# Shared expert computed with its units on the partitions, ahead of the down products

### What is the reference?

```python
def ffn(hidden_states, gate_w, shared_wg, shared_wu, shared_wd, exp_wg, exp_wu, exp_wd):   # x + 0.5 * ffn(layernorm(x))
    T = B * S                                   # 8 x 256 = 2048 tokens of 256
    xf = hidden_states.reshape(T, D)
    scores = jax.nn.sigmoid(xf @ gate_w.T)      # 8 experts
    topk_w, topk_idx = jax.lax.top_k(scores, TOP_K)              # 2 of them
    topk_w = topk_w / (topk_w.sum(axis=-1, keepdims=True) + 1e-20)
    topk_w = topk_w * SCALE
    shared_out = jax.nn.silu(xf @ shared_wg.T) * (xf @ shared_wu.T) @ shared_wd.T    # 352 units
    h = jax.nn.silu(jnp.einsum('td,efd->etf', xf, exp_wg)) * jnp.einsum('td,efd->etf', xf, exp_wu)
    all_out = jnp.einsum('etf,edf->etd', h, exp_wd)              # 176 units each
    picked = all_out[topk_idx, jnp.arange(T)[:, None]]
    routed_out = (topk_w[..., None] * picked).sum(axis=1)
    return (shared_out + routed_out).reshape(B, S, D)

x = x + 0.5 * ffn(layernorm(x), ...)
x = x + attention(layernorm(x), ...)            # latent attention, 16 heads, causal
x = x + 0.5 * ffn(layernorm(x), ...)
```

### What was edited?

- `up` runs over 12 units of work, four token tiles (512 columns) by one of three chunks of the shared expert's units (128, 128, 96). The gate or up weights are the standing operand, the tokens move, so the result has the units on the partitions: 144 matmuls of 512 columns for 192 of 352 in each block.
- Silu and the product of gate and up (`gated`, `middle`) work on 128x512 tiles, 12 times for 16 of 128x352.
- The 48 transposes `ht` of a block are gone; `high_hidden` and `low_hidden` read the hidden tile from the on-chip memory instead of from the matmul banks. All down products wait for all 12 units.
- The rest of the last chunk's partitions is zeroed in the hidden buffers (two memsets per block) in place of two banks.
- The order of the weight splits changes: `qa` before `e10`, and the splits on VectorE are placed at other steps, with `e00` after the last unit instead of among the down tiles.
- The comparison tiles `cgt` and `cge` move to other memory, which nothing else uses at that time.

```diff
--- before.py
+++ after.py
@@ -38,6 +38,9 @@
 ROW = HID + 2 * NE
 SHARED_CHUNKS = [(0, P), (P, P), (2 * P, SFF - 2 * P)]
 EA, EB = P, EFF - P
+
+QUAD = 4
+NH_PARTS = NT // QUAD * len(SHARED_CHUNKS)
 
 BATCHES = [(0, 4), (4, 10), (10, 16)]
 NG = NT // 2
@@ -136,6 +139,11 @@
         tab_r = sb("tab_r", [P, NS], I32)
         pad_r = sb("pad_r", [P, NE], I32)
         own_e = sb("own_e", [P, NS, NE])
+
+        compared = ExitStack()
+        cgt = sb("cgt", [P, 6, NE, NE], c=compared)
+        cge = sb("cge", [P, 6, NE, NE], c=compared)
+        compared.close()
         xh = [sb(f"xh{i}", [P, KH, P], F32R) for i in range(2)]
         xl = [sb(f"xl{i}", [P, KH, P], F32R) for i in range(2)]
 
@@ -241,14 +249,14 @@
         yg_rot = sb("yg_rot", [P, 2 * TPS, TOPK * HID], c=spent)
         yg_kv = sb("yg_kv", [P, 2, TOPK * HID], c=spent)
         spent.close()
-        hid_a = sb("hid_a", [P, 7, SFF])
+        hid_a = sb("hid_a", [P, 2, 3, QUAD * P])
         first_raws = ExitStack()
         gs_raw = sb("gs_raw", [P, KH, NE + 2 * SFF], c=first_raws)
         wsd_raw = sb("wsd_raw", [P, 3, HID], c=first_raws)
         wqa_raw = sb("wqa_raw", [P, KH, QA], c=first_raws)
         first_raws.close()
-        hid_b = sb("hid_b", [P, NT - 7, SFF])
-        silu = sb("silu", [P, 2, SFF])
+        hid_b = sb("hid_b", [P, 2, 3, QUAD * P])
+        silu = sb("silu", [P, 2, QUAD * P])
         hth = sb("hth", [P, 2, 3, P], F32R)
         htl = sb("htl", [P, 2, 3, P], F32R)
         st6 = sb("st6", [P, 2, 6])
@@ -259,8 +267,6 @@
         nmr = sb("nmr", [P, NT])
         en = sb("en", [P, NT, NE])
         sg = sb("sg", [P, NT, NE])
-        cgt = sb("cgt", [P, 6, NE, NE])
-        cge = sb("cge", [P, 6, NE, NE])
         cnt = sb("cnt", [P, 6, NE])
         oh = sb("oh", [P, NT, TOPK, NE])
         pos = sb("pos", [P, 6, NE])
@@ -281,8 +287,12 @@
         upto = cgt_flat[:, 0:NE * NE].rearrange("p (a b) -> p a b", a=NE)
         passed = cge_flat[:, 0:NS * NE].rearrange("p (s e) -> p s e", s=NS)
 
-        def hid(t):
-            return hid_a[:, t, :] if t < 7 else hid_b[:, t - 7, :]
+        def hid(q):
+
+            return (hid_a if q < 2 else hid_b)[:, q % 2, :, :]
+
+        def hid_of(t):
+            return hid(t // QUAD)[:, :, t % QUAD * P:(t % QUAD + 1) * P]
 
         B = [ctx.enter_context(nc.psum_tensor(f"B{i}", [P, 512], F32)) for i in range(8)]
         xs_d = nc.dram_tensor("xs_d", [ROWS, ROW], F32, kind="Internal").ap()
@@ -319,7 +329,6 @@
         v_link = sem("v_link")
         v_turn = sem("v_turn")
 
-        v_zero = sem("v_zero")
         v_st = sem("v_st")
         g_pow = sem("g_pow")
         g_rs = sem("g_rs")
@@ -343,7 +352,6 @@
         v_slot = sem("v_slot")
         v_tab = sem("v_tab")
         g_sc = sem("g_sc")
-        t_ht = sem("t_ht")
         a_hh = sem("a_hh")
         v_hl = sem("v_hl")
         t_dn = sem("t_dn")
@@ -412,7 +420,7 @@
         v_ux = sem("v_ux")
 
 
-        HIGH = ["gate", "up", "sd", "e10", "qa", "e11", "e00", "e01", "wa", "wb"]
+        HIGH = ["gate", "up", "sd", "qa", "e10", "e11", "e00", "e01", "wa", "wb"]
 
         def high_done(eng, name):
             eng.wait_ge(a_wh, HIGH.index(name) + 1)
@@ -630,18 +638,21 @@
                     last = tr(bank[:, t * NE:(t + 1) * NE], turned_logits(g)[1][:, j * P:(j + 1) * P], ident[0:NE, 0:NE])
                 last.then_inc(t_l, 1)
 
-            def up(f, t):
-                T = f * NT + t
-                if t == 1:
+            def up(f, i):
+                q, c = divmod(i, len(SHARED_CHUNKS))
+                a, w = SHARED_CHUNKS[c]
+                if i == 1:
                     pe.wait_ge(a_en, (f + 1) * len(BATCHES))
-                if t >= 2:
-                    pe.wait_ge(v_h, T - 1)
-                if T == 0:
+                if i >= 2:
+                    pe.wait_ge(v_h, f * NH_PARTS + i - 1)
+                if f == 0 and i == 0:
                     low_done(pe, "up")
-                for c, bank, s_ in ((slice(NE, NE + SFF), B[t % 2], t_g), (UP, B[2 + t % 2], t_u)):
+                tokens = slice(QUAD * q, QUAD * q + QUAD)
+                for base, bank, s_ in ((NE, B[i % 2], t_g), (NE + SFF, B[2 + i % 2], t_u)):
+                    units = slice(base + a, base + a + w)
                     for k in range(KH):
-                        last = split3(mm, bank[:, 0:SFF], xh_all[f][:, t, k, :], xl_all[f][:, t, k, :],
-                                      gs_h[:, k, c], gs_l[:, k, c], k == 0, k == KH - 1)
+                        last = split3(mm, bank[0:w, :], gs_h[:, k, units], gs_l[:, k, units],
+                                      xh_all[f][:, tokens, k, :], xl_all[f][:, tokens, k, :], k == 0, k == KH - 1)
                     last.then_inc(s_, 1)
 
             def ffn(f):
@@ -666,18 +677,6 @@
                 def count():
                     pe.wait_ge(v_mems, f + 1)
                     mm(B[6][:, 0:NE], ones[:, :].bitcast(F32), members[:, :], start=True, stop=True).then_inc(t_count, 1)
-
-                HT = (4, 7)
-
-                def ht(t):
-                    pe.wait_ge(v_h, T0 + t + 1)
-                    if t >= 2:
-                        pe.wait_ge(v_hl, T0 + t - 1)
-                    elif t == 0:
-                        pe.wait_ge(v_zero, f + 1)
-                    for i, (c, w) in enumerate(SHARED_CHUNKS):
-                        last = tr(B[HT[t % 2]][0:w, i * P:(i + 1) * P], hid(t)[:, c:c + w], ident[:, :])
-                    last.then_inc(t_ht, 1)
 
                 def down(t, after):
                     pe.wait_ge(v_hl, T0 + t + 1)
@@ -709,19 +708,15 @@
                         logits(f, g - 1)
                     ranks(g)
                 logits(f, NG - 1)
-                for t in range(NT):
-                    up(f, t)
-                    ranks(NG + t)
-                    if t == 4:
+                for i in range(NH_PARTS):
+                    up(f, i)
+                    ranks(NG + i)
+                    if i == 4:
                         count()
 
                 n = DOWNS_FIRST[f]
-                ht(0)
+                pe.wait_ge(v_h, (f + 1) * NH_PARTS)
                 for t in range(n):
-                    if t + 1 < n:
-                        ht(t + 1)
-                    if t == 0:
-                        pe.wait_ge(v_h, T0 + NT)
                     down(t, t >= 2)
 
 
@@ -794,10 +789,7 @@
 
                 if n < NT:
                     pe.wait_ge(a_ry, S0 + NS)
-                    ht(n)
                     for t in range(n, NT):
-                        if t + 1 < NT:
-                            ht(t + 1)
                         down(t, True)
 
             def query_weights(c):
@@ -996,7 +988,7 @@
                 copy(xh_all[f][:, t, :, :], B[6 + t % 2][:, 0:HID].rearrange("p (k n) -> p k n", k=KH)).then_inc(a_xh, 1)
 
             def ffn(f):
-                T0, S0, R0 = f * NT, f * NS, f * len(BATCHES)
+                T0, S0, R0, H0 = f * NT, f * NS, f * len(BATCHES), f * NH_PARTS
 
                 def high_weights(name):
                     ready = {"gate": (sp_gs, 16), "up": (sp_gu, 16), "sd": (sp_sd, 48), "qa": (sp_qa, 16),
@@ -1004,7 +996,7 @@
                     act.wait_ge(*(ready[name] if name in ready else (sp_we[name], 16)))
                     if name == "wa":
 
-                        act.wait_ge(t_u, NT)
+                        act.wait_ge(t_u, NH_PARTS)
                     if name == "sd":
                         w = SHARED_CHUNKS[2][1]
                         copy(wsd_h[:, 0:2, :], wsd_raw[:, 0:2, :])
@@ -1018,11 +1010,12 @@
                     fn(xn[:, t, 0:HID], x[:, t, :], ACT.Identity, bias=nmr[:, t:t + 1],
                        scale=rstd[:, t:t + 1]).then_inc(a_xn, 1)
 
-                def gated(t):
-                    act.wait_ge(t_g, T0 + t + 1)
-                    if t >= 2:
-                        act.wait_ge(v_h, T0 + t - 1)
-                    fn(silu[:, t % 2, :], B[t % 2][:, 0:SFF], ACT.Silu).then_inc(a_sl, 1)
+                def gated(i):
+                    w = SHARED_CHUNKS[i % len(SHARED_CHUNKS)][1]
+                    act.wait_ge(t_g, H0 + i + 1)
+                    if i >= 2:
+                        act.wait_ge(v_h, H0 + i - 1)
+                    fn(silu[0:w, i % 2, :], B[i % 2][0:w, :], ACT.Silu).then_inc(a_sl, 1)
 
                 def exponentials_of_gates(b):
                     a, z = BATCHES[b]
@@ -1031,11 +1024,10 @@
                        scale=-1.0).then_inc(a_en, 1)
 
                 def high_hidden(t):
-                    act.wait_ge(t_ht, T0 + t + 1)
+                    act.wait_ge(v_h, H0 + len(SHARED_CHUNKS) * (t // QUAD + 1))
                     if t >= 2:
                         act.wait_ge(t_dn, T0 + t - 1)
-                    copy(hth[:, t % 2, :, :],
-                         B[(4, 7)[t % 2]][:, 0:3 * P].rearrange("p (c n) -> p c n", c=3)).then_inc(a_hh, 1)
+                    copy(hth[:, t % 2, :, :], hid_of(t)).then_inc(a_hh, 1)
 
```

(57 more changed lines are left out.)

### What did one profiled run look like?

How to read it: one execution, slowest core, us unless ns; L and a number is a source line. 1 busy time by engine, 2 the same in 40 slices (tenths; PEclk the granted TensorE clock), 3 DMA queues, 4 the chain that set the end, 5 groups by cost and what they waited for, 6 DMA issues and landing times.

```text
span 782.8 us, 17217 instructions
## 1 busy us (share of the span) xinstructions
PE 701.3 (90%) x4706; PEld 606.5 (77%) x4706; DVE 556.5 (71%) x1717; ACT 449.1 (57%) x1439; POOL 360.0 (46%) x476
## 2 busy tenths in 40 slices
PE   4899799998859889999999999999997899999991
PEld 2699789897748677787787778778875799899981
DVE  5766877677566857878886786888665954777754
ACT  5534446566446657767676776767775412566630
POOL 3267215455137655345444434534442464355544
PEclk9999999999999999999999999999999999999996
DMA  9424129973402100000000000000002442444446
GB/s 324 197 101 143 59 82 273 281 240 113 162 0 67 56 1 2 1 1 2 0 0 0 0 0 0 0 0 0 1 2 92 180 152 93 115 127 130 122 148 216
DMA packets 40822, 68.14 MB, mean 87 GB/s; under 512 B 9985, under 2 KB 27873, under 8 KB 39457
## 3 DMA queue, kind: packets, MB, share of 16 engines
q1 hardware_dynamic: 33936, 48.15, 19.9%
q0 software_dynamic: 6816, 19.15, 6.4%
HBM read 41.85 MB, written 28.63 MB: 90 GB/s over the span
## 4 chain that ended last, share of the span: by engine, by line
PE 46%; issue 21%; POOL 14%; DVE 12%; DMA 3%; ACT 3%; SPq 0%; POOLq 0%; DVEq 0%; ACTq 0%
PE B L462 12%; PE B L464 9%; PE B L463 9%; POOL prob L1863 8%; POOL qsb L1857 3%; PE B L888 2%; PE B L735 2%; PE B L857 2%; DVE nmax L1665 2%; DVE B L1664 1%; PE B L607 1%; DMA yt_d<-yb,dest 1%; PE B L873 1%; PE B L679 1%; PE B L778 1%
## 5 line engine op out<-in xcount | busy, mean ns | idle before, releaser
L1863 POOL TENSOR_TENSOR prob<-prob,rcp 128x512 f32<-128x512 f32 x96 | 98.8, 1040 | 150.7 <-DVE rcp L1670 150.6
L1171 ACT ACTIVATE prob<-B,nmax 128x128 f32<-128x128 f32 (+1 forms) x256 | 106.1, 432 | 33.7 <-DVE nmax L1665 33.6
L1820 POOL DMA_INDIRECT yt_d<-yb,dest x78 | 77.2, 990 | 86.7 <-ACT yb L1103 73.7
L1801 POOL DMA_INDIRECT xs_d<-xn,slot x64 | 66.5, 1039 | 50.5 <-issue 30.1
L1665 DVE TENSOR_REDUCE nmax<-B 128x2 f32<-128x512 f32 (+1 forms) x96 | 66.4, 691 | 3.3
L1270 DVE TENSOR_TENSOR qtl<-B,qth 128x512 fp32r<-128x512 f32 x32 | 22.1, 689 | 63.4 <-ACT qth L1161 63.4
L462 PE MATMUL B<-we_h,rxh 128*128 x156 | 58.1, 373 | 5.3 <-DVE rxl L1270 2.8
L888 PE MATMUL B<-ident,prob 128*128 128x128 f32 x384 | 57.2, 278 | 0.3 <-ACT pt L1179 0.3
L1171 ACT ACTIVATION_READ_ACCUMULATOR prob<-B,nmax 128x1 f32 x256 | 55.1, 215 | 0.0
L857 PE MATMUL B<-ident,qsb 128*128 128x128 f32 x256 | 40.7, 283 | 15.9 <-POOL qsb L1857 15.9
L1090 ACT ACTIVATE rsilu<-B 128x176 f32<-128x176 f32 x78 | 24.8, 318 | 49.5 <-PE B L464 49.5
(11 more groups left out here) (243 smaller groups left out, 2420.7 us busy)
## 6 DMA issues: line engine op xcount, KB each, us to landing
xs<-xs_d SPq DMA_DIRECT2D x78, 136.0 KB
yg<-yt_d SPq DMA_DIRECT2D x16, 256.0 KB, 4.7
we_raw<-in_we SPq DMA_DIRECT2D x4, 704.0 KB, 9.7
xs_d<-in_padrows SPq DMA_DIRECT2D x16, 136.0 KB, 3.1
keep_d<-web SPq DMA_DIRECT2D x8, 256.0 KB, 3.0
yg_kv<-yt_d SPq DMA_DIRECT2D x8, 256.0 KB, 2.7
web<-keep_d SPq DMA_DIRECT2D x2, 1024.0 KB, 9.8
out<-x SPq DMA_DIRECT2D x16, 128.0 KB, 3.3
```

The source lines that it names most:

```text
L1171: last = fn(prob[:, u, i * w:(i + 1) * w], B[u][:, i * w:(i + 1) * w], ACT.Exp, bias=nmax[:, u, i:i + 1], accum_out=rsum[:, u, i:i + 1])
L1801: G.indirect_dma_start(out=xs_d[:, :], out_offset=bass.IndirectOffsetOnAxis(slot[:, t, j:j + 1], 0), in_=xn[:, t, :], in_offset=None).then ...
L1820: G.indirect_dma_start(out=yt_d[:, :], out_offset=bass.IndirectOffsetOnAxis(dest[:, s % 4:s % 4 + 1], 0), in_=yb[:, s % NY, :], in_offset= ...
L1863: G.tensor_tensor(place, place, rcp[:, u, 0:nh].unsqueeze(2).broadcast_to([P, nh, 512 // nh]), ALU.mult).then_inc(g_n, 1)
```

### How long did it take before?

| | |
|---|---|
| median of 3 runs | 789.31 us (788.81 to 790.67) |
| the profiled execution's own time | 784.72 us |
| its span | 782.8 us |
| PE busy | 701.3 us (90%), 4706 matmuls |
| PEld busy | 606.5 us (77%) |
| DVE busy | 556.5 us (71%) |
| ACT busy | 449.1 us (57%) |
| POOL busy | 360.0 us (46%) |
| mean granted TensorE clock | 0.979 of full |

### What was predicted before the run?

TensorE was taken to bound gate and up, VectorE the first block's down stage afterwards. A net 3 us there and 2 us at the tail, with 1 us possibly lost, gave 3 to 5 us gain: 785.0 us (780.5 to 789.5).

### Did it help?

Change in run time: +1.8%.

| | before | changed |
|---|---|---|
| median | 789.06 us (785.75 to 790.67, 4 runs) | 801.59 us (800.97 to 803.18, 4 runs) |
| span of the profiled execution | 782.8 us | 799.8 us |
| PE busy, matmuls | 701.3 us, 4706 | 701.0 us, 4514 |
| mean granted TensorE clock | 0.979 | 0.969 |

The ratio is 1.0183, 95% interval 1.0153 to 1.0214: the kernel became slower by 12.5 us, where 785 us was forecast.

What follows compares the result with a forecast made beforehand.

Steps and rivals of the forecast that it cites:

- Gate and up products: Gate and up stage, each block: 512-column products step at about 0.23 us, adding 1.9 us; fewer VectorE waits may return 0.5 us.
- the 1.4 us more: Gate and up stage, per block: 1.9 us added by the longer products, less 0.5 us from fewer waits on VectorE.
- First block's down stage: Down products without transposes: 29.5 us falls to 25 us, VectorE bounding; gain 4.5 us, net of gate and up 3 us.
- the reading of the path: Second block, first eight tiles: experts wait for scattered rows, so nothing gained; idle TensorE at low clock may lose 1 us.
- the tail's credit: Second block, last eight tiles: 8 x 0.3 us plus first transposes, about 2.7 us, of which 2 us survive the transfers.
- The strongest rival named in the forecast: Wide products step at 0.25 us, TensorE half clock some 4 us behind each new idle stretch: about 791.5 us; slower 0.09.

Runs made afterwards that it cites:

- e00: Not a run: the fourth part of the routed experts' weights; changed kernel plus eight idle instructions, passes over it and the third part put back: 786.82 us.
- e01: Not a run: the third part of the routed experts' weights; changed kernel plus eight idle instructions, passes over it and the fourth part put back: 786.82 us.

### Why was the prediction wrong?

It forecast 785.0 us (780.5 to 789.5), a gain of 3 to 5 us. The kernel took 801.59 us, against 789.06 before.

**The main cause stood in no term of the sum: the forecast put nothing on the attention.** It lies there, in code that the diff does not touch: where VectorE's loop begins in its stream of instructions. The change takes six instructions off that stream ahead of a loop of 310, which then begins at number 830 and not 836. From there each return to the head costs VectorE two waits, 2.40 and 1.78 us at the first return, in which it waits for no other engine; the two returns make 8.5 us, and the attention grows by 11.7 us. With eight idle instructions ahead of the loop, and nothing else altered, the changed kernel took 789.53 us. With six idle ones taken out of the unchanged kernel that one took 799.59 us where it takes 787.79 us. So the position alone costs some 12 us. Queue 14, which carries instructions, moved 0.38 MB with the bad position and 0.29 to 0.30 MB with the good one, in both kernels. By the Trainium skill, "Runtime: NRT & Kernel Launch", section "Instruction fetch mechanics", an engine keeps two blocks of 256 instructions and has to load the target of a branch that is in neither; the runs show the cost and that six instructions decide it, and they agree with a loop that fits two blocks before the change and touches a third after it. The exact place of the boundary was not measured. The rest of the 11.7 us, 3.2 us beyond the 8.5 us of waits, comes with a lower clock: over the attention the granted clock was 0.99 before and 0.97 in the changed kernel, and TensorE was busy for 363.3 and 368.5 us with the same work. The unchanged kernel with six idle instructions fewer has the same 0.97 and 368.2 us, and the changed one with eight more has 0.99 and 363.1 us.

**Gate and up products: the step right, the stage too long in the forecast.** The forecast was 0.23 us from one 512-column product to the next, and 1.9 us more for the block, less 0.5 us for shorter waits. The step is 0.23 us (43.11 to 43.35). The first block's stage is 1.5 us shorter in this pair of traces (36.3 for 37.8 us), but part of that is luck. The kernel before had a gap of 0.5 us on TensorE, waiting for the routing on VectorE, and half clock behind it (granted 0.57 from 50 to 54 us); no trace of the new form has either. The kernel before also began the stage slowly, its products 0.29 us apart for 0.16 until 39.74 us, and the changed kernel did not. With the eight idle instructions alone added it did (0.43 us apart for 0.23 over some 4 us), and the stage took 38.4 us. In all, the first block's stage took 36.3 to 38.4 us in five traces of the new form, and 37.8 and 37.0 us in two of the old; the second block's took 36.5 us in all five, and 37.6 and 35.8 us. So the 1.4 us more did not show, and a gain is not shown either.

**First block's down stage: this step failed.** It was forecast to fall from 29.5 to 25 us, because TensorE loses three transposes for each tile and VectorE's work adds up to 22 us. It rose to 33.2 us, from 29.6 us by the same cut. The sum took VectorE's work as if it could be laid end to end. With two tiles in flight it can't: a weight pass (VectorE taking the low part of a weight tile, 1.6 to 2.3 us) holds up the next low part, TensorE runs dry (waits of up to 2.1 us behind the low parts and one of 2.8 us at the start, 9.3 us in all, against 5.3 us before), VectorE then waits for TensorE (8.4 us ahead of `x`, against 4.2 before), and TensorE comes back at half clock for some us: granted 0.87 and 0.71 in the windows 76.5 to 90 and 90 to 100 us, where it was 1.00 before. Here are these windows of the changed kernel, and then of the kernel before (busy PE, PEld, DVE, ACT, POOL, granted clock, DMA share, GB/s):

```profile
76.50:90.00 13.50, 10.05 (x63) 9.26 (x63) 8.95 (x14) 6.89 (x9) 6.29 (x7) 0.87 0.18 61
90.00:100.00 10.00, 7.27 (x37) 7.07 (x38) 6.25 (x11) 1.54 (x3) 0.00 (x0) 0.71 0.17 45
```

```profile
76.50:90.00 13.50, 10.50 (x85) 9.75 (x85) 10.90 (x17) 6.76 (x9) 6.09 (x7) 1.00 0.15 55
90.00:100.00 10.00, 8.58 (x71) 8.30 (x72) 7.45 (x13) 2.40 (x5) 0.00 (x0) 1.00 0.21 57
```

Three runs, all with the eight idle instructions added, show that the passes were the limit. With idle transposes put back on TensorE the stage stayed at 33.0 us: they took some 5 us (45 at 0.11 us, an estimate from their step), while TensorE's waits fell from 9.2 to 5.9 us and its down products at half clock from 45 to 23 of 144. With the passes behind the first tile cut in halves, and the one ahead of the first tile (over `e00`, a quarter of the routed experts' weights for gate and up) one unit earlier under matmuls, it fell to 26.9 us, with no product at half clock, and the kernel to 783.04 us, 6.5 us below the same kernel without that by the medians and 4.7 us by the ratios. Putting the whole passes over e00 and e01 back behind the second and the fourth tile, where they stood before, gave 29.8 us, the length before the change: with those passes in their old places, taking the transposes away was worth nothing there, because waits and half clock took their place. How the 26.9 us divide between the halves and the earlier pass is open.

**Second block: the reading of the path was right, the tail's credit was too large.** The eight tiles ahead of the routed experts were said to gain nothing, because the experts wait for the scattered rows: TensorE now idles 2.62 us there and the experts start 63.8 us after the block's last statistics, for 63.1 before. This is not the new form's doing: the unchanged kernel with six idle instructions fewer idled 2.82 us there and started them after 64.2 us. The eight tiles behind the experts were to gain 2.7 us, 2 us of it to stay. From the first down product to VectorE's last addition they took 10.7 us for 12.8, but most of that is clock: the granted clock there was 0.87 before and 1.00 in the changed kernel. Where it was 1.00, the old form took 11.3 us and the new one 10.5 and 10.7 us, so the transposes were worth 0.6 to 0.8 us. The block as a whole is 180.9 us for 180.8, and 180.1 to 183.2 us in seven traces, in which such a gain can't be seen.

**Left open.** The stretch of the routed experts in the first block is 2.7 us longer in the changed kernel's trace. It was 101.5 us before, 104.1 in the changed kernel, 102.2 to 103.3 in the kernels with a good position of the loop, and 102.5 in the unchanged kernel with six idle instructions fewer, so part of it is the spread from trace to trace. No run was made for it.

Without the accident of position the change is even: with the eight idle instructions the ratio is 1.0021 (0.9997 to 1.0045), which leaves no room for the 3 to 5 us of gain either. The strongest rival named in the forecast, half clock behind new idle stretches of TensorE, was at work in the down stage. It was to come with wide products that step at 0.25 us and to end at about 791.5 us, a figure for which the forecast gives no working; the wide products stepped at 0.23 us, and 801.59 us came by another way.

### What carries over to other kernels?

An edit that adds or removes a handful of instructions ahead of a loop can move an engine's loop in its instruction stream, and a long loop (310 instructions here) may then pay at every return. Look for "issue" waits on the first instruction of a loop body, ask how much the instruction queue moved, and test it with a few idle instructions, before you credit or blame the edit itself.

A sum of an engine's work bounds a stage only if the stage can run ahead. Where two tiles are in flight, one long pass between them stops both engines; cut it to less than a tile's slack, or put it where the other engine has matmuls enough.

### What did the runs show of the hardware?

- A return to the head of VectorE's loop of 310 instructions cost 4.2 to 4.3 us, as two waits of 2.4 to 2.5 and 1.8 us, when the loop began at number 830 of its stream, both in the changed kernel and in the unchanged one with six instructions less. It had no such wait when it began at number 836, 838 or 841.
- Behind a wait of 1.67 us on TensorE the granted clock was at half in the changed kernel's down stage (0.50 from 91 to 94 us), and the products of 256 columns then followed each other every 0.21 us for 0.12.
- The 512-column products of one stage began 0.43 us apart in two traces of the new form and 0.23 us apart in three, although the record of the granted clock shows 1.00 there in all; why is open.
- Matmuls of 512 columns with 96 standing columns take as long as with 128: 392 to 403 ns in the means, 0.23 us apart.
- VectorE's subtraction over 128x384 takes 554 to 556 ns from the on-chip memory and 554 ns from a matmul bank; ScalarE's copy of the same tile takes 509 to 512 ns from the on-chip memory and 479 ns from a bank.
